# Sizes of the sample chunks in a two-layer pairwise-interaction kernel: three of 30 become 32, the last of 20 becomes 14

## The edit

It cuts the same 512 samples otherwise: chunks 1 to 3 have 32 samples instead of 30, and the last has 14 instead of 20. There are still 17 chunks. Chunks 1 to 3 take 11 gathers each instead of 10 and the last 5 instead of 7, so that there are 164 gathers instead of 163. The column at which the MLP is cut in two (`LATE`) moves from sample 492 to sample 498.

```diff
-SIZES = [18] + [30] * 3 + [32] * 12 + [20]
+SIZES = [18] + [32] * 15 + [14]
 CH = len(SIZES)
 FIRST = [sum(SIZES[:c]) for c in range(CH)]
 WIDTHS = [D * size for size in SIZES]
...
-GATHERS = [6] + [10] * 15 + [7]
+GATHERS = [6, 11, 11, 11] + [10] * 12 + [5]
```

## The computation

```python
e = jnp.stack([tbl_f[ids[:, f]] for f in range(39)], axis=1)          # (512, 39, 16)
z0 = einsum('bid,bjd->bdij', e, e).reshape(B, 16, 39 * 39)
cur0 = relu(einsum('bdk,kl->bld', z0, W0))                            # W0 (1521, 128)
next_h, direct0 = split(cur0, 2, axis=1)                              # 64 and 64
z1 = einsum('bid,bjd->bdij', e, next_h).reshape(B, 16, 39 * 64)
cur1 = relu(einsum('bdk,kl->bld', z1, W1))                            # W1 (2496, 128)
z = concatenate([direct0, cur1], axis=1).sum(-1)                      # (512, 192)
h = relu(concatenate([z, dense_ctx], 1) @ W_top1 + b_top1)            # (512, 512)
h = relu(h @ W_top2 + b_top2)                                         # (512, 256)
y = h @ W_top3                                                        # (512, 1)
```

## The kernel as it stood

| quantity | value |
|---|---|
| device time, 3 runs | 429.14, 429.23, 431.64 us |
| profiled execution | 429.14 us, span 427.3 us |
| granted TensorE clock | 0.999 of full speed |
| TensorE matmul busy | 421.2 us (99%), 1140 records |
| VectorE busy | 298.4 us (70%) |
| GpSimd busy | 253.8 us (59%), in the first 22 of 40 slices nearly always at 7 or 8 tenths |
| table gathers | 163, mean 1262 ns each |
| chain that ended last | PE 98%, ACT 1%, DVE 1% |
| end of the last chunk, 320 columns: ACT `cur`, DVE `zin_b` | 0.44 us, 0.49 us |
| a layer 1 record at 512, 480, 320 and 288 columns | 592, 566, 435 and 408 ns |

### Its profile

One profiled execution on the slowest core, in us unless ns is written; L12 is line 12 of the kernel. 1 busy time (PEld: TensorE's weight loads), 2 busy tenths in 40 slices (PEclk: granted clock), 3 DMA queues, 4 the chain that ended last, 5 costly groups with the idle time before them and its releaser, 6 DMA issues.

```text
span 427.3 us, 3200 instructions
## 1 busy us (share of the span) xinstructions
PE 421.2 (99%) x1140; PEld 206.9 (48%) x1140; DVE 298.4 (70%) x297; ACT 39.1 (9%) x73; POOL 253.8 (59%) x204
## 2 busy tenths in 40 slices
PE   8999999999999999999999999999999999999997
PEld 3675646544444444444444444444444444454555
DVE  3337595787697697869787778778787877777500
ACT  1221202000000000000000000000000000000122
POOL 5777778868788888888888876888450051000000
PEclk9999999999999999999999999999999999999999
DMA  4731451066515742571566054713463051503000
GB/s 136 186 68 16 88 98 14 5 141 212 90 34 116 235 79 46 149 202 23 100 209 147 8 109 147 194 25 61 137 195 72 10 125 41 98 2 61 1 0 2
DMA packets 24183, 39.28 MB, mean 92 GB/s; under 512 B 6330, under 2 KB 13158, under 8 KB 24039
## 3 DMA queue, kind: packets, MB, share of 16 engines
q10 hardware_dynamic: 9648, 17.19, 20.5%
q0 software_dynamic: 9776, 17.90, 15.3%
q1 hardware_dynamic: 4742, 3.99, 3.4%
HBM read 21.86 MB, written 1.01 MB: 54 GB/s over the span
## 4 chain that ended last, share of the span: by engine, by line
PE 98%; ACT 1%; DVE 1%; issue 0%; DVEq 0%; ACTq 0%
PE acc L307 64%; PE acc L295 23%; PE h_ps L354 3%; PE acc L360 3%; PE acc L329 2%; PE h_ps L319 2%; PE acc L338 0%; PE acc L354 0%; ACT x L459 0%; ACT h L425 0%; DVE prod L511 0%; DVE prod L492 0%; PE h_ps L370 0%; DVE zin_b L524 0%; DVE zeros L528 0%
## 5 line engine op out<-in xcount | busy, mean ns | idle before, releaser
L307 PE MATMUL acc<-prod,w_sb 128*128 128x512 f32 (+3 forms) x680 | 278.4, 568 | 0.4 <-DVE prod L511 0.4
L250 POOL DMA_INDIRECT e<-table,rows_sb x163 | 205.6, 1262 | 49.6 <-issue 49.1
L511 DVE TENSOR_TENSOR prod<-x,h 128x1024 f32<-128x1024 f32 (+3 forms) x170 | 194.9, 1161 | 57.4 <-PE acc L307 31.6
L307 PEld LDWEIGHTS acc<-prod,w_sb 128*128 128x128 f32 x680 | 129.0, 190 | 147.4 <-issue 141.1
L295 PE MATMUL acc<-prod,w_sum 128*128 128x512 f32 (+3 forms) x238 | 99.2, 568 | 1.5 <-ACT x L459 1.3
L492 DVE TENSOR_TENSOR prod<-x 128x1024 f32<-128x1024 f32 (+3 forms) x51 | 58.1, 1160 | 40.6 <-ACT x L459 20.7
L261 POOL DMA_INDIRECT x<-x_pair,index_sb x35 | 47.3, 1351 | 48.2 <-DVE prod L511 29.1
L295 PEld LDWEIGHTS acc<-prod,w_sum 128*128 128x128 f32 x238 | 45.0, 190 | 52.3 <-issue 48.5
L440 ACT ACTIVATE cur<-acc 128x512 f32<-128x512 f32 (+3 forms) x17 | 9.7, 572 | 178.0 <-PE acc L307 178.0
L419 ACT ACTIVATE h_direct<-acc 128x512 f32<-128x512 f32 (+3 forms) x17 | 9.7, 572 | 161.7 <-PE acc L295 161.7
L524 DVE TENSOR_REDUCE zin_b<-cur 128x32 f32<-128x512 f32 (+3 forms) x17 | 11.0, 648 | 12.5 <-ACT cur L440 12.5
(11 more groups left out here) (26 smaller groups left out, 40.2 us busy)
## 6 DMA issues: line engine op xcount, KB each, us to landing
h<-h_direct ACTq DMA_DIRECT2D x48, 256.0 KB, 5.8
h<-h_direct ACTq DMA_DIRECT2D x12, 240.0 KB, 5.5
e<-table,rows_sb POOLq DMA_INDIRECT x163, 3.2
w_sb<-w SPq DMA_DIRECT2D x1, 1280.0 KB, 9.2
x_pair<-e SPq DMA_DIRECT2D x36, 24.4 KB
h<-h_direct ACTq DMA_DIRECT2D x4, 160.0 KB, 3.6
x<-x_pair,index_sb POOLq DMA_INDIRECT x35, 5.6
wt_sb<-wt SPq DMA_DIRECT2D x1, 512.0 KB
```

The lines of the kernel that those rows point to most:

```text
L250: pool.indirect_dma_start(out=e[:, c % ES, k * D:(k + 1) * D], out_offset=None, in_=table, in_offset=bass.IndirectOffsetOnAxis(ap=rows_sb[ ...
L307: ins = nc.tensor.matmul(acc1[c % 2][:, 0:WIDTHS[c]], w1_sb[:, t, :], prod[:, u % RING, n, 0:WIDTHS[c]], start=(t == 0), stop=(t == TILES1 ...
L511: nc.vector.tensor_tensor(prod[:, u % RING, :, 0:WIDTHS[c]], x_at(c)[:, a, :].unsqueeze(1).broadcast_to([P, 2, WIDTHS[c]]), h[:, c % 2, 2 ...
```

## Forecast, written ahead of the run

TensorE was taken to bound the kernel from first pick to last chunk; wider picks and first MLP part, less a shorter tail, summed to +0.8 us with no new wait, for 430.0 us, range 429.2 to 431.3 us.

## Measured

New time over old: 1.0096, so slower.

The changed kernel takes 434.65 us (median of 6 executions, 432.90 to 435.18) against 429.19 us of the kernel before (6 executions, 428.96 to 431.64). These six alone would give a ratio of 1.0127. The ratio of 1.0096 (95% interval 1.0069 to 1.0124: about 1% slower) is taken from 24 executions of the changed kernel, from 431.92 to 436.03 us, with a median of 433.32 us. They lie in two groups: thirteen of 431.9 to 433.4 us at a mean granted clock of 0.996 to 0.998, and eleven of 434.0 to 436.0 us at 0.992 to 0.995. Five of the six are of the second group. The profiled execution took 432.95 us, with a span of 431.1 us and a clock of 0.998; it is of the first.

What follows compares the result with a forecast made beforehand.

Steps and rivals of the forecast that it cites:

- TensorE pays by the column, and that larger chunks bring nothing: Layer 1 chunks on TensorE: 512 columns take 17.17 us, 480 take 16.10 us, both 0.838 ns a column; no gain from size.
- three picks grow by 0.27 us each, the first MLP part by 0.2 us, and the tail gives 0.2 us back: +0.8 us: TensorE's picks of chunks 1 to 3, first MLP part and last ACT and DVE passes: together +0.8 us.
- the last gather of chunk 1 is there 1 us ahead of its pick: GpSimd's added gather for pick 1: landed at 28.2 us, just ahead of the pick at 29.18 us.
- a gather lands about 1.5 us after its end: GpSimd's table gathers: about 1.5 us to land, an estimate, applied to pick 1; no new wait expected.
- the load of chunks 4 and 5 keeps its lead: Load after three more gathers: it and TensorE's use both move 4.5 us; chunk 4's first product keeps 1.1 us lead.
- the strongest way to be slower is waits at pick 1 and for chunk 4, for 434.5 us: Gathers slip more than matmuls; TensorE waits at both places, some 5 us in all; slower by over 1% given 0.06.

## Looking back

### Why the prediction was wrong

The change was predicted to move nothing of note (430.0 us, range 429.2 to 431.3); its first six executions took 434.65 us, and all 24 had a median of 433.32 us, about 1% more than before (ratio 1.0096, 1.0069 to 1.0124). The main cause is one wait that the prediction did not have. With one gather more for chunk 1 and one more for chunk 2, the last table gather of chunk 2 starts at 41.58 us, while the copies that spread the layer 0 result of chunk 1 over the partitions (1 MB, begun at 41.18 us) are in flight. It lands after 6.4 us instead of 3.1 us, and TensorE waits 2.7 us for it before the pick of chunk 2 (the matrices that spread the gathered rows). With the copies held back until the gathers had landed, the same gather, issued at the same time, landed after 3.1 us and the wait was gone; with that one condition taken out again, it was back (2.6 us).

- **That TensorE pays by the column, and that larger chunks bring nothing.** It held. A chunk of 512 columns takes 17.17 us after as before, and the chunks that grew take it too.
- **That three picks grow by 0.27 us each, the first MLP part by 0.2 us, and the tail gives 0.2 us back: +0.8 us.** It held nearly. The pick of chunk 3 went from 4.08 to 4.34 us, the two wide groups of the MLP from 6.60 to 6.68 us each, ACT's and DVE's last passes from 0.45 and 0.50 to 0.37 and 0.40 us. With the new sizes and the old number of gathers (two samples of each of three chunks left out) the kernel took 429.63 us, and its quickest execution was 0.6 us over the quickest of before.
- **That the last gather of chunk 1 is there 1 us ahead of its pick.** There was no room at all. In the changed kernel the pick's matmuls did not wait, but its first weight load waited 0.5 us for that gather; with the old sizes and the added gathers the matmuls waited 0.4 us as well. There the gather started at 25.61 us and ran for 0.97 us, and the pick began only at 29.50 us, where 1.5 us of landing would have given 28.1 us.
- **That a gather lands about 1.5 us after its end, so that "I expect no new wait".** This is the step that failed. The landing time was an estimate that fits a quiet stretch (2.3 us after the start of a gather that runs for 0.94 us) and was used as a constant, and only the pick of chunk 1 and the load of chunk 4 were looked at. The pick of chunk 2 was not worked out. By that constant it would have passed: the gather ended at 43.10 us, would have landed at 44.6 us, and was wanted at about 45.4 us, when the matmuls before it end. That is what happened with the copies out of the way. In their company it landed 4.9 us after its end.
- **That the load of chunks 4 and 5 keeps its lead.** The changed kernel doesn't contradict it, but hides the question: TensorE comes there 7.5 us later instead of 4.5. With the wait at the pick of chunk 2 taken away (the copies held back), the first contraction of chunk 4 waited 1.2 us, since the store ahead of that load met the next such copy and took 6.37 us. With three gathers fewer in chunk 3 besides (eight of its samples left out), that wait was 0.2 us and the time 430.43 us instead of 432.37 us. So this lead was too thin to be counted on.
- **What the prediction had no term for: the clock.** With such a wait the granted clock drops to 0.50 for some 3.4 us in part of the executions, and the pick that runs in it takes 6.0 to 6.1 us instead of the 4.1 to 4.6 us at full clock. This is seen in the traces of two kernels with that wait: the changed kernel with the copies issued by SyncE, and the old sizes with the added gathers. The changed kernel was itself traced only in a quick execution, at full clock there; that its two groups of times (431.9 to 433.4 us at a mean clock of 0.996 to 0.998, 434.0 to 436.0 us at 0.992 to 0.995) differ by this is concluded from their mean clocks. With 14 gathers instead of 11 for chunk 2 the wait was 5.3 us, all four executions paid the low clock, for twice as long, and the kernel took 438.70 us. The Trainium skill, TensorE: Matmul & The Clock Gate, section "HAM oscillation — how this bites in real kernels", says that a wait for a DMA can throttle TensorE again, so that the next group of matmuls starts cold. The traces agree: the clock fell from 1.00 to 0.50 within 0.3 us of the end of the waits of 2.2 and 2.6 us (it was 0.88 and 0.91 on the mean from 46 to 48 us, and the picks began at 47.50 and 47.91 us) and 0.7 us ahead of the end of the one of 5.3 us (0.86 from 49 to 50 us, with the pick at 50.46 us), and the pick ran at 0.50 each time.
- **That the strongest way to be slower is waits at pick 1 and for chunk 4, for 434.5 us.** The time came close to the median of the first six, but by another way, so that it was luck: gathers did slip against the matmuls, but at the pick of chunk 2, and in the slower group of executions a good third of the loss beyond the picks is not waiting but a slow clock.

Added up from durations: 0.6 to 1.1 us for the picks, the MLP and the rest of TensorE's work (the quickest executions with the sizes alone, and the 431.1 us span less its wait and the span of before) and 2.7 us for the wait make 3.3 to 3.8 us. The thirteen quicker ones of the 24 executions have a median of 432.88 us, 3.7 us over before. The low clock adds 1.5 to 1.9 us (the pick with and without it), for 4.8 to 5.7 us; the eleven slower ones have a median of 434.82 us, 5.6 us over before. Five of the first six are of the slower ones, so that 434.65 us is more than the usual. The kernel before had 429.19 us in its first six executions, but a median of 430.65 us in later runs, so that the size of the loss also hangs on its own scatter.

The Trainium skill, DMA: Bandwidth & Descriptors, section "Issuing engines are not separate DMA queues", says that transfers started by ScalarE, SyncE or GpSimd run on the same 16 DMA engines and interleave. The runs agree: the gather landed 6.4 us after its start whether ACT or SP had issued the copy, and after 3.1 us only when the copy was not there.

### What to carry to other kernels

When a change adds work to a queue that another engine waits for, work out the time of every consumer of that queue, and read for each what else is on the DMA engines when its last transfer is in flight: a small gather takes the landing time of its company, not its own. Here two gathers more, some 3 us of issue, moved a gather from the quiet side of a large copy to the other. Issued that late but without the copy it would have been in time; with it, it cost 2.7 us of waiting and, in about half of the executions, 1.5 to 1.9 us more of low clock. Ordering the copy behind the gather brought no wait for the copy's own reader, which came later. Behind a wait like these in front of TensorE (2.2 us and more), count the next matmuls at half the clock too, as a cost that some executions pay. Once a wait is mended, look for the next consumer that it had sheltered.

### What the runs showed of the hardware

- A gather of 64-byte rows lands 2.2 to 3.5 us after its start in quiet stretches. When it starts 0.4 to 0.5 us after a copy of about 1 MB has begun, it lands after 5.4 us (before) to 6.4 us (after), in six traces. The next ones, which start 2 to 5 us after the beginning of that copy, land after 3.7 to 4.7 us: the first behind the copy fares worst, in these traces.
- The last store of a chunk's rows to DRAM took 6.37 us to land when it went out 1.4 us after such a copy had begun (one case).
- TensorE's clock fell with waits of 2.2 to 2.7 us in some executions of one and the same kernel and not in others, and with one of 5.3 us in all four. The stretch at 0.50 was 3.4 us in the first case and 6.8 us in the second.
- With the sizes of the change and the gathers of before, twelve executions lay within 1.5 us, where the kernel before, run beside it, had 6.7 us of scatter. Both have the same number of gathers ahead of the early picks; why that one scatters stays open.
